# New per-engine instruction lists for an adaLN transformer block on eight cores

**Profile.** The page is one execution under the profiler, slowest core; times in us unless marked ns, Lnnn a source line. Parts: engine busy times, 40 slices in busy tenths (PEclk is TensorE's granted clock), DMA queues, the critical chain, the costliest instruction groups (busy, mean ns, idle before and its releaser), DMA issues.

```text
span 115.1 us, 2231 instructions; the slowest of 8 cores (112.4 to 115.1 us)
## 1 busy us (share of the span) xinstructions
PE 98.4 (86%) x699; PEld 67.8 (59%) x699; DVE 100.8 (88%) x265; ACT 79.2 (69%) x295; POOL 58.9 (51%) x95
## 2 busy tenths in 40 slices
PE   3975996997997879986999897999998895999790
PEld 3974685764875544664455574455554763858670
DVE  0857999799949998698999999999999999999940
ACT  3835955936949999999999999999991131333030
POOL 6781898590097110056241358987966647062110
PEclk9999999555579999999999999999999999999999
DMA  1884048502860067993771000000000001000021
GB/s 46 194 198 150 0 154 214 156 34 71 240 210 26 3 97 161 307 333 97 237 206 37 0 0 0 0 0 9 0 0 0 6 0 46 0 0 0 0 91 48
DMA packets 9479, 9.70 MB, mean 84 GB/s; under 512 B 886, under 2 KB 8824, under 8 KB 9468
## 3 DMA queue, kind: packets, MB, share of 16 engines
q1 hardware_dynamic: 9180, 9.43, 29.7%
q10 hardware_dynamic: 288, 0.13, 0.5%
HBM read 5.89 MB, written 3.68 MB: 83 GB/s over the span
## 4 chain that ended last, share of the span: by engine, by line
DVE 53%; ACT 18%; PE 13%; DMA 7%; issue 3%; SPq 2%
DVE neg_max L764 13%; ACT probs L576 9%; ACT probs L578 9%; DMA w_ff<-w_ffn 5%; PE banks L1086 3%; DVE w_mag L657 3%; PE banks L1147 3%; DVE hid L865 3%; DVE hid_am L870 2%; DVE hid_q L894 2%; DVE hid_q L247 2%; DVE silu_g L851 2%; DVE h L857 2%; DVE hid_mag L657 2%; PE banks L1125 2%
## 5 line engine op out<-in xcount | busy, mean ns | idle before, releaser
L764 DVE TENSOR_REDUCE neg_max<-banks 128x2 f32<-128x512 f32 x64 | 41.6, 676 | 2.7 <-PE banks L1122 1.9
L576 ACT ACTIVATE probs<-banks,neg_max 128x256 f32<-128x256 f32 x64 | 35.2, 549 | 5.6 <-DVE neg_max L764 5.6
L578 ACT ACTIVATE probs<-banks,neg_max 128x256 f32<-128x256 f32 x64 | 35.3, 552 | 0.0
L1125 PE MATMUL banks<-v_stack,k_stack 128*128 128x256 f32 x48 | 17.9, 378 | 4.3 <-ACT probs L578 4.0
L1147 PE MATMUL banks<-probs,q_z 128*32 128x256 f32 x256 | 18.0, 387 | 0.6 <-DVE kv_lo L749 0.3
L578 ACT ACTIVATION_READ_ACCUMULATOR probs<-banks,neg_max 128x1 f32 x64 | 18.3, 286 | 0.0
L1125 PEld LDWEIGHTS banks<-v_stack,k_stack 128*128 128x128 f32 x48 | 9.0, 187 | 15.7 <-ACT probs L578 14.2
L576 ACT ACTIVATION_READ_ACCUMULATOR probs<-banks,neg_max 128x1 f32 x64 | 17.9, 280 | 0.0
L1067 PE MATMUL banks<-ident 128*128 128x128 f32 x83 | 17.2, 304 | 0.0
L1126 PE MATMUL banks<-v_stack,k_stack 128*128 128x256 f32 x48 | 13.3, 281 | 0.0
L1065 PE MATMUL banks<-ident 128*128 128x128 f32 x45 | 11.7, 283 | 1.8 <-POOL ident L342 1.8
(11 more groups left out here) (150 smaller groups left out, 219.7 us busy)
## 6 DMA issues: line engine op xcount, KB each, us to landing
split_dram<-kv_hi SPq DMA_DIRECT2D x6, 256.0 KB, 3.3
split_dram<-kv_lo SPq DMA_DIRECT2D x6, 256.0 KB, 3.8
v_stack<-split_dram SPq DMA_DIRECT2D x3, 512.0 KB, 4.3
k_stack<-split_dram SPq DMA_DIRECT2D x12, 128.0 KB, 3.4
mod_bc<-mod_dram SPq DMA_DIRECT2D x4, 256.0 KB, 6.8
x_in<-x SPq DMA_DIRECT2D x4, 128.0 KB, 3.8
w_ff<-w_ffn SPq DMA_DIRECT2D x2, 192.0 KB, 6.0
out<-out_t SPq DMA_DIRECT2D x3, 128.0 KB, 1.7
```

Source lines behind the costliest of these rows:

```text
L576: first = nc.scalar.activation(probs[p][:, h, 0, :], scores_of(j)[:, 0, :], ACT.Exp, bias=neg_max[:, p, n:n + 1], accum_out=row_sum[:, p, ...
L578: nc.scalar.activation(probs[p][:, h, 1, :], scores_of(j)[:, 1, :], ACT.Exp, bias=neg_max[:, p, n + 1:n + 2], accum_out=row_sum[:, p, h, 1 ...
L764: return nc.vector.tensor_reduce(neg_max[:, b % 2, 2 * j:2 * j + 2], scores_of(j), AX.X, ALU.max, negate=True).then_inc(max_one_done, 1)
L1125: first = nc.tensor.matmul(to[:, 0, :], k_stack[p][:, h, 0:128], v_stack[p][:, g, :], start=True, stop=True)
```

**Starting point.**

- time, median of 2 runs: 116.29 us (116.04 to 116.54)
- the profiled execution's own time: 116.78 us
- its span on the slowest core (core 6): 115.1 us; the cores span 112.4 to 115.1 us
- busy: PE: 98.4 us (86%)
- busy: DVE: 100.8 us (88%)
- busy: ACT: 79.2 us (69%)
- busy: POOL: 58.9 us (51%)
- mean granted TensorE clock, core 6: 0.941

**Task.**

```python
mod = (silu(c) @ wmod).reshape(32, 6, 1, 128)
sa, ca, ga, sb, cb, gb = (mod[:, i] for i in range(6))
ga = (2 * (ga >= 0) - 1) * maximum(abs(ga), 0.25)      # gb likewise
h = layernorm(x) * (1 + ca) + sa                       # x: 32 x 256 x 128
x = x + ga * attn(h)
h = layernorm(x) * (1 + cb) + sb
x = x + gb * ffn(h)
# attn: q, k, v = (h @ W + b).reshape(b, 16 heads, 8, t)
#   attn = softmax(einsum('bhdt,bhds->bhts', k, v) * temperature)
#   out  = einsum('bhdt,bhts->bhds', q, attn).reshape(b, t, d)
# ffn: every operand goes through a blockwise FP4 rounding (blocks of 16,
#   scale = absmax / 6, grid 0 .5 1 1.5 2 3 4 6), 128 -> 352 -> 128,
#   silu(gate) * up between the two products
```

**Change tried.** Every engine gets a new list, and the PSUM banks of many tiles are renumbered. The arithmetic and the number of heads, batches and tiles stay.

- Sync: x of batch 0 is followed by w_ff block 0, x of batch 1, the biases and w_ff block 1; x of batches 3 and 2 come last. Key stores go ahead of value stores, and stacks and modulations are loaded in another order.
- GpSimd: the order of clears and of the weights' quantiser steps is new; h2_y(0), h2_sub(0), hid_scale(1, 1), hid_y(1, 1), hid_add(1, *), hid_add(2, 1) and others come to it from VectorE, and h2_y(3), q_scaled(1), q_scaled_part(3, 3) and hid_rescale(3, 1) leave it for VectorE.
- ScalarE: clears half of `select` and k_stack 0; the heads of each batch come in another order; h_out(3) and q_out(1) go ahead of the first exponentials, and hidT_out(0, *) goes between the last heads.
- VectorE: `gates` and `gates_floor` go ahead of the first heads; k_hi(3) goes from batch 1 to batch 0 and waits for split_stored[1][0]; residual2(1) goes ahead of the quantiser of batch 3.
- TensorE: `condition` goes ahead of the first transpose; seven pairs of idle transposes stand in batch 0, from the fifth exponential pair on, where ten stood behind the ninth and two behind the twelfth; there are fewer behind the last head.

```diff
@@ sync engine: DMA issues @@
-            load_x(0); load_x(1); load_x(3); load_x(2); load_ff(0); load_bias(); load_ff(2); load_w_qkv()
-            load_ff(1); load_gates_w(); sp.wait_ge(v_hi_done, 2); store_split(1, 1, 0); sp.wait_ge(k_hi_done, 2)
-            store_split(1, 0, 0); sp.wait_ge(v_lo_done, 2); store_split(1, 1, 1); sp.wait_ge(k_lo_done, 2)
-            store_split(1, 0, 1); sp.wait_ge(split_stored[1][1], 32); load_v_stack(1); sp.wait_ge(v_hi_done, 3)
-            store_split(2, 1, 0); sp.wait_ge(split_stored[1][0], 32); sp.wait_ge(pool_zero_k_done, 3)
-            load_k_stack(1, 0); load_k_stack(1, 1); load_k_stack(1, 2); store_split(2, 0, 0)
...
+            load_x(0); load_ff(0); load_x(1); load_bias(); load_ff(1); load_gates_w(); load_w_qkv(); load_x(3)
+            load_ff(2); load_x(2); sp.wait_ge(k_hi_done, 2); store_split(1, 0, 0); sp.wait_ge(v_lo_done, 2)
+            store_split(1, 1, 1); sp.wait_ge(k_lo_done, 2); store_split(1, 0, 1); store_split(1, 1, 0)
+            sp.wait_ge(split_stored[1][1], 32); load_v_stack(1); sp.wait_ge(gates_signed_done, 1); store_mod()
+            sp.wait_ge(k_hi_done, 3); store_split(3, 0, 0); sp.wait_ge(split_stored[1][0], 32)
+            sp.wait_ge(pool_zero_k_done, 4); load_k_stack(1, 0); load_k_stack(1, 1); sp.wait_ge(v_hi_done, 3)
+            store_split(2, 1, 0); sp.wait_ge(mod_stored, 16); load_mod(0); sp.wait_ge(v_lo_done, 3)
...
@@ gpsimd: list up to the end of batch 0 @@
-            make_ident(); zero_select(1)._wait_ge(make_ident_done, 1); zero_select(0); zero_bias(); one_bias()
-            rstd1_pow(0)._wait_ge(variance1_done, 1); rstd1_pow(1)._wait_ge(variance1_done, 2)
-            pool.wait_ge(mean1_done, 2); normalise1(1)._wait_ge(rstd1_pow_done, 2); zero_k(0, 2)
-            ff_scale(0)._wait_ge(ff_max_done, 1); ff_y(0)._wait_ge(ff_recip_done, 1)
-            ff_scale(1)._wait_ge(ff_max_done, 3); rstd1_pow(3); rstd1_pow(2)
-            normalise1(2)._wait_ge(rstd1_pow_done, 4); ff_y(1)._wait_ge(ff_recip_done, 3)
-            ff_add(0)._wait_ge(ff_magic_done, 1); ff_y(2); zero_k(0, 1)._wait_ge(first_stacks_done, 4)
-            ff_sub(0)._wait_ge(ff_add_done, 1); normalise1(3)._wait_ge(mean1_done, 4); zero_q(0)
-            ff_rescale(0)._wait_ge(ff_sub_done, 1); zero_k(1, 2); zero_k(0, 0); ff_add(2)._wait_ge(ff_magic_done, 3)
-            ff_add(1); ff_sub(2)._wait_ge(ff_add_done, 2); ff_rescale(2)._wait_ge(ff_sub_done, 2); ff_sub(1)
...
+            make_ident(); zero_bias(); zero_select(0)._wait_ge(make_ident_done, 1); one_bias()
+            rstd1_pow(0)._wait_ge(variance1_done, 1); pool.wait_ge(mean1_done, 1)
+            normalise1(0)._wait_ge(rstd1_pow_done, 1); rstd1_pow(1)._wait_ge(variance1_done, 2)
+            ff_y(1)._wait_ge(ff_recip_done, 1); rstd1_pow(3)._wait_ge(variance1_done, 3)
+            pool.wait_ge(rstd1_pow_done, 3); normalise1(3)._wait_ge(mean1_done, 3); zero_k(1, 2)
+            rstd1_pow(2)._wait_ge(variance1_done, 4); pool.wait_ge(rstd1_pow_done, 4)
+            normalise1(2)._wait_ge(mean1_done, 4); ff_scale(0); zero_q(1); ff_scale(2); zero_k(1, 3)
+            ff_y(0)._wait_ge(ff_recip_done, 2); zero_k(0, 1); zero_k(1, 1); ff_y(2)._wait_ge(ff_recip_done, 3)
+            ff_add(1); ff_sub(1)._wait_ge(ff_add_done, 1); ff_rescale(1)._wait_ge(ff_sub_done, 1)
+            ff_add(0)._wait_ge(ff_magic_done, 2); ff_sub(0)._wait_ge(ff_add_done, 2)
...
@@ scalar: list up to the first exponentials @@
-            load_columns(); load_w_mod(); zero_q(1)._wait_ge(make_ident_done, 1); zero_k(1, 3)
+            load_w_mod(); load_columns(); zero_select(1)._wait_ge(make_ident_done, 1); zero_k(0, 2)
             condition_tanh()._wait_ge(columns_loaded, 16); act.wait_ge(zero_bias_done, 1)
-            biases_hi()._wait_ge(bias_loaded, 16); h_out(0)._wait_ge(shift_and_scale_done, 1)
-            h_out(1)._wait_ge(x_transpose_done, 2); zero_k(0, 3); zero_k(1, 1); q_out(0)._wait_ge(q_proj_done, 1)
-            zero_k(1, 0); stack_out(2)._wait_ge(first_stacks_done, 1); stack_out(1)._wait_ge(first_stacks_done, 2)
-            stack_out(3)._wait_ge(first_stacks_done, 3); stack_out(0)._wait_ge(first_stacks_done, 4)
...
+            biases_hi()._wait_ge(bias_loaded, 16); zero_k(0, 3); act.wait_ge(x_transpose_done, 1)
+            h_out(0)._wait_ge(shift_and_scale_done, 1); h_out(1)._wait_ge(x_transpose_done, 2); zero_q(0)
+            q_out(0)._wait_ge(q_proj_done, 1); zero_k(1, 0); stack_out(3)._wait_ge(first_stacks_done, 1)
+            h_out(3)._wait_ge(x_transpose_done, 3); q_out(1); stack_out(0)._wait_ge(first_stacks_done, 3)
+            stack_out(1); stack_out(2)._wait_ge(first_stacks_done, 4); exps(0, 3)._wait_ge(max_one_done, 1)
...
@@ vector: list through batch 0, and its end @@
-            eps(); selection(1, 1)._wait_ge(zero_select_done, 1); stats1_rows(0)._wait_ge(x_loaded[0], 16)
-            selection(0, 1)._wait_ge(zero_select_done, 2); variance1(0)._wait_ge(stats1_rows_done, 1); mean1(0)
-            stats1_rows(1)._wait_ge(x_loaded[1], 16); selection(0, 0); variance1(1)._wait_ge(stats1_rows_done, 2)
-            mean1(1); stats1_rows(3)._wait_ge(x_loaded[3], 16); selection(1, 0)
-            normalise1(0)._wait_ge(rstd1_pow_done, 1); condition_silu()._wait_ge(condition_tanh_done, 1)
-            stats1_rows(2)._wait_ge(x_loaded[2], 16); ff_max(0)._wait_ge(ff_loaded[0], 16)
-            variance1(2)._wait_ge(stats1_rows_done, 4); mean1(2); shift_and_scale()._wait_ge(condition_done, 1)
-            biases_lo()._wait_ge(biases_hi_done, 1); variance1(3); ff_max(2)._wait_ge(ff_loaded[2], 16)
-            ff_scale(2)._wait_ge(ff_max_done, 2); ff_recip(0)._wait_ge(pool_ff_scale_done, 1)
-            ff_recip(2)._wait_ge(dve_ff_scale_done, 1); ff_max(1)._wait_ge(ff_loaded[1], 16)
-            k_hi(0)._wait_ge(kv_proj_done, 1); v_hi(0); ff_exponent(0)._wait_ge(ff_y_done, 1)
-            ff_recip(1)._wait_ge(pool_ff_scale_done, 2); v_lo(0)._wait_ge(v_hi_done, 1)
-            ff_magic(0)._wait_ge(ff_exponent_done, 1); k_lo(0); v_hi(1)._wait_ge(kv_proj_done, 2); k_hi(1)
-            v_lo(1)._wait_ge(v_hi_done, 2); k_lo(1)._wait_ge(k_hi_done, 2); gates()._wait_ge(gates_ps_done, 1)
-            ff_exponent(1)._wait_ge(ff_y_done, 2); max_one(0, 2)._wait_ge(scores_done, 1)
-            ff_magic(1)._wait_ge(ff_exponent_done, 2); h_out(2)._wait_ge(x_transpose_done, 3)
-            max_one(0, 1)._wait_ge(scores_done, 2); max_one(0, 0)._wait_ge(scores_done, 4); max_one(0, 3); mean1(3)
-            k_hi(2)._wait_ge(kv_proj_done, 3); max_one(0, 6)._wait_ge(scores_done, 5)
-            ff_exponent(2)._wait_ge(ff_y_done, 3); max_one(0, 5)._wait_ge(scores_done, 6); v_hi(2)
-            q_out(2)._wait_ge(q_proj_done, 2); max_one(0, 4)._wait_ge(scores_done, 7)
-            max_one(0, 7)._wait_ge(scores_done, 8); k_lo(2)._wait_ge(k_hi_done, 3)
-            q_out(1)._wait_ge(q_proj_done, 3); v_lo(2); max_one(0, 10); ff_out(0)._wait_ge(ff_transpose_done, 1)
-            max_one(0, 9); ff_magic(2); max_one(0, 11)._wait_ge(scores_done, 11)
...
-            hid_add(3, 0)._wait_ge(hid_magic_done, 8); hid_sub(3, 0)._wait_ge(dve_hid_add_done, 6); hid_sub(3, 1)
-            hid_rescale(3, 0)._wait_ge(dve_hid_sub_done, 3); dve.wait_ge(out_stored[0], 16)
-            residual2(2)._wait_ge(down_proj_done, 6); residual2(1); gate_down_weights(3)
-            dve.wait_ge(down_proj_done, 7); residual2_half(3, 0)._wait_ge(out_stored[1], 16)
-            residual2_half(3, 1)._wait_ge(down_proj_done, 8)
...
+            selection(1, 1)._wait_ge(act_zero_select_done, 1); eps(); stats1_rows(0)._wait_ge(x_loaded[0], 16)
+            selection(0, 1)._wait_ge(pool_zero_select_done, 1); selection(0, 0)
+            variance1(0)._wait_ge(stats1_rows_done, 1); selection(1, 0); mean1(0)
+            stats1_rows(1)._wait_ge(x_loaded[1], 16); variance1(1)._wait_ge(stats1_rows_done, 2); mean1(1)
+            ff_max(1)._wait_ge(ff_loaded[1], 16); condition_silu()._wait_ge(condition_tanh_done, 1)
+            ff_scale(1)._wait_ge(ff_max_done, 1); biases_lo()._wait_ge(biases_hi_done, 1)
+            shift_and_scale()._wait_ge(condition_done, 1); normalise1(1)._wait_ge(rstd1_pow_done, 2)
+            ff_recip(1)._wait_ge(dve_ff_scale_done, 1); gates()._wait_ge(gates_ps_done, 1)
+            stats1_rows(3)._wait_ge(x_loaded[3], 16); ff_exponent(1)._wait_ge(ff_y_done, 1)
+            k_hi(0)._wait_ge(kv_proj_done, 1); variance1(3)._wait_ge(stats1_rows_done, 3); v_hi(0)
+            ff_magic(1)._wait_ge(ff_exponent_done, 1); v_lo(0)._wait_ge(v_hi_done, 1); mean1(3); k_lo(0)
+            ff_max(0)._wait_ge(ff_loaded[0], 16); stats1_rows(2)._wait_ge(x_loaded[2], 16)
+            v_hi(1)._wait_ge(kv_proj_done, 2); variance1(2)._wait_ge(stats1_rows_done, 4)
+            ff_max(2)._wait_ge(ff_loaded[2], 16); gates_floor(); k_hi(1); mean1(2); v_lo(1)._wait_ge(v_hi_done, 2)
+            k_lo(1)._wait_ge(k_hi_done, 2); max_one(0, 3)._wait_ge(scores_done, 1); gates_signed()
```

(108 more changed lines are left out.)

724 lines of the change are left out of this document (343 added, 381 removed).

**Forecast.** It took ScalarE's 64 exponential pairs, 18 to 86 us, as the bound, with 5.65 us idle in batch 0. Terms -3.0 + 0.8 + 0.5 - 0.6 - 0.8 = -3.1 us gave 113.2 us, range 110.8 to 116.0.

**After the run.** The kernel now needs 4.0% more time.

The new kernel is slower: 121.88 us (median of 11 runs, 120.20 to 122.71) against 116.63 us for the kernel before (median of 10), a ratio of 1.040 with a 95% interval of 1.033 to 1.047. The forecast was 113.2 us. The profiled execution took 120.29 us. Medians are over all runs of a kernel, ratios and intervals over its fast runs alone, those in which no half of the chip was held at a lower clock, so that the two can disagree.

The account below looks back on a forecast made before the run.

Parts of the forecast that it names:

- 3.0 us taken back in batch 0: Batch 0, 18 to 34 us: less clearing and idle transposes recover 3.0 of ScalarE's 5.65 idle us.
- may keep the clock from falling: Batch 0: idle transposes between the scores may hold TensorE's clock up or bring it back earlier; within the 3.0 us.
- The strongest way to the other side: Batch 0: k_hi(3)'s key stores some 3 us late, clock falls as early, 117 us; slower by over 2% had 0.08.
- The largest hole that the prediction named: Batch 0: VectorE's ff_exponent(2) lasts 2.73 us beside GpSimd's two clears, then ScalarE idles 2.22 us.
- Later start, 0.8 us charged: Before the first exponential: w_ff wait ahead of the condition's silu, gates' four steps ahead of k_hi(0); 0.8 us later.
- The copies in ScalarE's stream, 0.5 us charged: ScalarE's exponential stream: two hidT_out moved in, less one h_out moved out, cost 0.5 us.
- VectorE's work behind the last head, -0.6 us: Behind the stream: add, subtract and y steps go to GpSimd, one rescale and one y return; about 0.6 us less.
- The wait for the store at the end, -0.8 us: Last halves: 1.53 us store wait goes; transpose, copy and projection behind a VectorE rescale replace it; about 0.8 us less.
- The clears: Batch 0, the stretch of ff_exponent(2): the new lists clear less there, part of the 3.0 us taken back.

**Why the prediction was wrong.**

**The main cause.** The new order makes TensorE stand still for 1.21 to 1.90 us in the middle of batch 0, because VectorE's k_hi(3) waits there for two key stores of batch 1. Behind this hole the granted clock falls from 2.4 to 1.2 GHz on most cores and stays down for 17 us (four of eight cores of the profiled execution). With twelve idle transposes put into the hole, and nothing else changed, the kernel took 117.6 us instead of 121.9 (1.005 of the kernel before, and not 1.040), with one core of 88 at a mean clock below 0.93 where 82 of 104 were. A kernel timed in the same session, with the hole left as it was and only the end of batch 3 reordered, had 33 of 40 cores below 0.93. The hole itself cost what VectorE's wait costs, which was still there in that run; the 4.3 us are the clock's.

**The step that failed: 3.0 us taken back in batch 0.** The prediction found ScalarE idle for 5.65 us in that stretch and took 3.0 us of them back, by less clearing and by idle transposes that "may keep the clock from falling". Where the clock fell, the heads of batch 0 took 20.8 us instead of 19.4, so +1.4 us and not -3.0. Where it stayed up they took 16.6 us, -2.8 us, but the new order earned next to nothing of that: in the kernel before, with a hole of 0.91 us in TensorE's work filled by idle transposes, a core whose clock stayed up took 16.7 us for the same heads. What batch 0 had to give lay in the clock, and there the new kernel lost. The idle transposes of the new kernel stand behind the fifth pair of exponentials, and TensorE's hole comes before them. The strongest way to the other side did name the wait of k_hi(3) and a clock that falls, but priced them at 117 us and treated late stores (3 us) as the danger. A wait of 0.80 to 1.50 us was enough.

The Trainium skill, page "TensorE: Matmul & The Clock Gate", section "A second HAM failure mode: psum-queue depth-cycling", tells of a kernel whose TensorE "micro-idles" between groups of matmuls often enough that its clock goes to and fro between the two levels. This case agrees in part: no core of the new kernel's profile stood still for longer than 1.90 us in batch 0, and the clock fell; it did not go to and fro there, but fell behind one hole and stayed down for 17 us.

**A premise read from one core.** The largest hole that the prediction named, 2.22 us of ScalarE behind a VectorE step of 2.73 us beside GpSimd's clears, was that of the slowest core alone. On the other seven cores of the kernel before the same step took 1.15 or 1.16 us, on core 0 for example:

```profile
21.34 1.16 DVE L657 TENSOR_SCALAR w_mag<-w_ff 128x352 int16<-128x352 int16 x1
```

**Later start, 0.8 us charged.** It was not there: 17.65 us to the first exponential before, 17.4 to 17.75 after. VectorE's wait for the w_ff block was 1.54 us on the slowest core before and 2.57 us on the slowest core after, but between nothing and 1.6 us on the others, and the first exponential did not move in the median.

**The copies in ScalarE's stream, 0.5 us charged.** The term was mis-sized, and this is the second cause of the miss. The heads of batch 3 took 17.5 us instead of 14.6 on every core, whatever its clock: 2.8 us and not 0.5. VectorE is busy in all of it, before (14.70 of 14.70 us, 41 steps) and after (17.50 of 17.50 us, 47 steps); ScalarE was full before too (14.70 us), but is not after (16.19 us). What makes the stretch long is VectorE's longer list there, not ScalarE's copies. Windows between the same two heads, kernel before on core 0, then the new kernel on core 5 (PE, PEld, DVE, ACT, POOL):

```profile
67.80:82.50 14.70, 13.95 (x129) 7.65 (x129) 14.70 (x41) 14.70 (x66) 12.57 (x22) 1.00 0.01 2
82.50:112.80 30.30, 23.90 (x183) 18.02 (x183) 26.03 (x84) 7.39 (x20) 11.53 (x16) 1.00 0.06 18
```

```profile
65.30:82.80 17.50, 16.07 (x144) 9.22 (x143) 17.50 (x47) 16.19 (x67) 14.73 (x26) 1.00 0.00 1
82.80:112.30 29.50, 19.32 (x143) 13.37 (x141) 25.17 (x75) 6.54 (x16) 12.17 (x17) 1.00 0.06 19
```

From the first exponential to the end VectorE is busy for 86.0 us in the kernel before and 87.0 us in the new one (medians of the cores): for the steps given to GpSimd others came back. With the last head's scores and maximum moved ahead, beside the filled hole, the heads of batch 3 took 16.2 us, but the stretch behind them grew from 30.3 to 32.4 us and the kernel gained nothing (1.011 of the kernel before, against 1.005 with the fill alone), so ScalarE's hole ahead of the last head is not what costs. That VectorE's list of that stretch is the cause is read from the windows; no run shortened that list.

**VectorE's work behind the last head, -0.6 us.** Right in kind: its busy time there fell from 26.03 to 25.17 us, and the stretch from 30.3 to 29.6 us with the clock up.

**The wait for the store at the end, -0.8 us.** The store wait of 1.53 us did go, but waits for TensorE's projections took its place in full: 1.19 and 0.38 us on core 5, 1.97 and 0.99 us on core 4. Gain: none.

**The clears.** In the new kernel the step that took 2.73 us on one core takes 0.33 to 0.66 us, and the step that now meets the clears, of another weight block, 0.35 us on six cores and 0.57 and 0.63 us on the two where VectorE waited shortest. It depends on the wait, though. With k_hi(3) moved later, VectorE came to the latter early, it took 1.89 us beside two clears of 1.84 us together, TensorE's hole was back (1.33 to 1.37 us), and the clock fell on all eight cores of the profiled execution; that kernel took 120.2 us (four runs). The page "SBUF — State Buffer" of the Trainium skill, section "Who interferes with whom", says that VectorE's `tensor_scalar` can take the port pair that it shares with GpSimd, and that whoever comes second is blocked for the other's whole instruction. The step that begins 0.17 us into the first of the two clears (0.96 us) agrees in kind; it was held through the second as well, and ends 0.22 us behind it.

**Sum.** On the cores whose clock stayed up, -2.8 us of batch 0, +1.1 us of batches 1 and 2, +2.8 us of batch 3 and -0.7 us behind it nearly cancel: they took 112.3 to 114.6 us, where the cores of the kernel before took 112.4 to 115.1. The 1.1 us go with short falls of the clock; core 5 of the new kernel, which had none, took 30.9 us there, no more than before. The fall of the clock adds 4.2 us to batch 0 on the cores that it hits, and the slowest of eight is timed. So the new order is worse at an equal clock too: in the sessions of the experiments 12 of 208 cores of the kernel before had a mean clock of 0.98 or more and took 109.2 to 111.6 us, and 11 of 104 of the new one took 111.6 to 113.9 us. That the filled kernel is level with the kernel before (1.005) goes with its better clock (mean 0.972, against 0.932 of the kernel before timed beside it).

**What to carry to other kernels.**

In a stage where TensorE is loosely fed, look for the stretches in which it stands still for a microsecond and ask what comes behind them at half clock: here a VectorE step that waited for a DMA cost a hole of 1.2 to 1.9 us and then 4 us of clock. Idle transposes helped where they stood in the hole itself, and those already standing later in the stage did not; nor did one fill help the kernel before, so try it rather than count on it. When work is moved between engines, sum the busy time of the engine that is full over the whole span; if the sum stays, a shorter stage may have made another one longer. Read all cores, not the slowest alone: here the same program ran in 112 and in 119 us on neighbouring cores, and that difference was the finding.

**What the runs showed of the hardware that I had not expected.**

- The clock's fall differs from core to core for the same program, and the length of the hole alone does not decide it: with holes of 1.21 to 1.90 us, cores 3 (1.21), 5 (1.27), 6 (1.62) and 2 (1.74 us) kept the clock up, and cores 4 (1.66), 7 (1.75), 1 (1.80) and 0 (1.90 us) lost it. In the run with only the end of batch 3 reordered a core with 1.30 us lost it and two with 1.43 and 1.67 us kept it. What else decides it is open.
- In the kernel before, with the first hole filled, the clock fell on core 0 behind holes of only 0.26 and 0.30 us, while core 7 kept it up with holes of 0.29 and 0.65 us. Short holes do not make the clock safe; whether they brought the fall is not shown.
- The half-clock stretch of batch 0 lasted 13.7 us on six cores of the kernel before (10.2 and 17.1 us on the other two) and 17.1 us on each of the four cores of the new one, though TensorE is busy in nearly all of it (17.00 of 17.00 us from 24 to 41 us on core 4).
